# Second layer's two normalises on ScalarE, as scale and shift

### What does this kernel compute?

```python
x = x + tanh(g_xattn[0]) * L0_attention(layernorm(x), ctx)
x = x + tanh(g_ffn[0])   * L0_experts(layernorm(x))            # 16 experts, top 2, and a shared one
x = x + tanh(g_xattn[1]) * L1_attention(layernorm(x), ctx, ctx)
x = x + tanh(g_ffn[1])   * (layernorm(x) @ w_l.T + bias)
```

### What does the change do?

ScalarE normalises as Identity(scale * x + shift), where scale is 1/sqrt(variance + eps) and shift is -mean * scale. GpSimd computes both in three small operations, and each of the two kinds of statistics (mix and residual) has five numbers and semaphores of its own. VectorE's waits on GpSimd in this stage are gone; it waits for ScalarE's earlier normalise of the same kind before it overwrites that kind's numbers.

```diff
+        moments = sb("moments", [P, 2, 5])
...
 # GpSimd
+            def root_shift(kind):
+                ready = (s.mix_stats_ready, s.res_stats_ready)[kind]
+                m = moments[:, kind, :]
+                pool.wait_ge(ready, 1)
+                pool.sem_clear(ready)
+                pool.tensor_scalar(m[:, 2:3], m[:, 1:2], EPS, None, ALU.add).then_inc(s.veps3_ready, 1)
+                pool.wait_ge(s.veps3_ready, 1)
+                pool.sem_clear(s.veps3_ready)
+                pool.tensor_tensor(m[:, 3:4], m[:, 2:3], consts[:, 0:1], ALU.pow).then_inc(s.scale3_ready, 1)
+                pool.wait_ge(s.scale3_ready, 1)
+                pool.sem_clear(s.scale3_ready)
+                pool.tensor_scalar(m[:, 4:5], m[:, 0:1], m[:, 3:4], -1.0, ALU.mult, ALU.mult
+                                   ).then_inc((s.mix_shift_ready, s.res_shift_ready)[kind], 1)
             def turn3(i):
                 if follows(i, 2):
-                    root()
+                    root_shift(0)
                 if follows(i, 4):
                     gather(i + 4)
                 if later(i):
-                    root()
+                    root_shift(1)
                     add_bias(i - 1)
...
 # ScalarE
+            def normalise_mix(i):
+                sc.wait_ge(s.mix_shift_ready, 1)
+                sc.sem_clear(s.mix_shift_ready)
+                if later(i):
+                    sc.wait_ge(s.q3_done, i)
+                sc.activation(xn[:, :], row_tile(i), ACT.Identity, bias=moments[:, 0, 4:5],
+                              scale=moments[:, 0, 3:4]).then_inc(s.xn_ready, 1)
+            def normalise_residual(i):
+                sc.wait_ge(s.res_shift_ready, 1)
+                sc.sem_clear(s.res_shift_ready)
+                if later(i):
+                    sc.wait_ge(s.xf_turned, i)
+                sc.activation(xf, row_tile(i), ACT.Identity, bias=moments[:, 1, 4:5],
+                              scale=moments[:, 1, 3:4]).then_inc(s.normed, 1)
             def turn3(i):
...
                 sc.activation(pr, pr, ACT.Exp, scale=LH ** -0.5).then_inc(s.e3_done, 1)
+                if follows(i, 2):
+                    normalise_mix(i + 2)
                 sc.wait_ge(s.pT_done, i + 1)
                 sc.activation(prT, ps[:, 6, :], ACT.Copy).then_inc(s.prT_ready, 1)
...
                 if follows(i, 1):
                     copy_v(i + 1)
+                if later(i):
+                    normalise_residual(i - 1)
                 sc.wait_ge(s.wo3_done, i + 1)
...
 # VectorE
+            def row_statistics(i, kind):
+                part_statistics(row_tile(i))
+                dve.wait_ge(s.halves_ready, 1)
+                dve.sem_clear(s.halves_ready)
+                dve.bn_aggr(moments[:, kind, 0:2], stats[:, :]).then_inc((s.mix_stats_ready, s.res_stats_ready)[kind], 1)
             def mix(i, n, u):
...
+                    elif later(i):
+                        dve.wait_ge(s.xn_ready, i)
...
-                statistics(row_tile(i))
+                row_statistics(i, 0)
-            def finish_mix(i):
-                root_in()
-                if later(i):
-                    dve.wait_ge(s.q3_done, i)
-                normalise(row_tile(i), xn[:, :], s.xn_ready)
...
             def residual3(i):
                 dve.wait_ge(s.xo3_ready, i + 1)
+                if later(i):
+                    dve.wait_ge(s.normed, i)
...
-                statistics(row_tile(i))
+                row_statistics(i, 1)
-            def finish_residual3(i):
-                root_in()
-                if later(i):
-                    dve.wait_ge(s.xf_turned, i)
-                normalise(row_tile(i), xf, s.normed)
             def turn3(i, n, u):
...
                 dve.tensor_tensor(d3v, d3v, per_head(r3), ALU.mult).then_inc(s.p3_ready, 1)
-                if follows(i, 2):
-                    finish_mix(i + 2)
                 if later(i):
                     residual3(i - 1)
...
                 if later(i, 2):
                     finish(i - 2)
-                if later(i):
-                    finish_residual3(i - 1)
```

More of the change, by code:

```diff
@@ L222, in build @@
         for name in """zeroed small_loaded layer1_loaded shared_loaded iota_done ident_done gates_done gbias_done x_loaded ctx_loaded
-                experts_loaded stats_ready veps_ready rstd_ready a_normed b_normed normed
+                experts_loaded stats_ready veps_ready rstd_ready mix_stats_ready res_stats_ready veps3_ready scale3_ready mix_shift_ready res_shift_ready a_normed b_normed normed
                 late_loaded
@@ L665, in copy_xf, with row_tile @@
                 sc.activation(xfT, ps[:, 5, :], ACT.Copy).then_inc(s.xfT_ready, 1)
+            def row_tile(i):
+                return X[:, bass.ds(i, 1), :].squeeze(1)
+            def normalise_mix(i):
[12 more added lines that the diff above has]
+                              scale=moments[:, 1, 3:4]).then_inc(s.normed, 1)
             def turn3(i):
@@ L689, in _ @@
                 sc.activation(wlT[:, k, :], ps[:, WL_BANKS[k], :], ACT.Copy).then_inc(s.wlT_ready, 1)
+            normalise_mix(0)
+            normalise_mix(1)
             turn3(0)
             turn3(1)
-            with sc.Fori(2, TILES - 1) as i:
+            with sc.Fori(2, TILES - 2) as i:
                 turn3(i)
+            turn3(TILES - 2)
             turn3(TILES - 1)
             copy_xf(TILES - 2)
+            normalise_residual(TILES - 1)
             copy_xf(TILES - 1)
@@ L1087, in turn3 @@
                     finish(i - 2)
-                if later(i):
-                    finish_residual3(i - 1)
             mix(0, 0, 0)
-            finish_mix(0)
             mix(1, 0, 1)
@@ L1095, in _ @@
                 copy_qk(0, m)
-            finish_mix(1)
             turn3(0, 0, 2)
@@ L1105, in _ @@
             finish(TILES - 2)
-            finish_residual3(TILES - 1)
             finish(TILES - 1)
```

### What does the profiler show before the change?

One profiled execution on the slowest core, in us unless ns is written; L12 is line 12 of the kernel. 1 busy time (PEld: TensorE's weight loads), 2 busy tenths in 40 slices (PEclk: granted clock), 3 DMA queues, 4 the chain that ended last, 5 costly groups with the idle time before them and its releaser, 6 DMA issues.

```text
span 974.7 us, 21062 instructions
## 1 busy us (share of the span) xinstructions
PE 860.3 (88%) x7920; PEld 548.1 (56%) x7921; DVE 753.9 (77%) x1080; ACT 262.8 (27%) x473; POOL 259.0 (27%) x347
## 2 busy tenths in 40 slices
PE   4779999999999999999999868999999668899996
PEld 1455666466556556664665556666666354555552
DVE  5778888888888898888888776565555468888873
ACT  1111212112111212121121103444444324454452
POOL 2011011111111110111111215565555134544421
PEclk9779999999999999999999978999999969999999
DMA  6011011101110110000000053444543322332310
GB/s 228 3 64 66 24 43 65 65 0 65 65 54 11 65 65 22 11 32 32 0 22 11 2 187 112 150 129 150 162 140 129 135 76 87 90 113 88 97 43 33
DMA packets 32297, 71.46 MB, mean 73 GB/s; under 512 B 6161, under 2 KB 6289, under 8 KB 32017
## 3 DMA queue, kind: packets, MB, share of 16 engines
q1 hardware_dynamic: 25568, 50.15, 14.7%
q0 software_dynamic: 6400, 20.98, 7.8%
q10 hardware_dynamic: 304, 0.01, 0.0%
HBM read 50.14 MB, written 20.97 MB: 73 GB/s over the span
## 4 chain that ended last, share of the span: by engine, by line
PE 56%; DVE 22%; issue 8%; POOL 7%; DMA 4%; ACT 2%; DVEq 1%; POOLq 0%; SPq 0%; ACTq 0%
PE ps L1113 52%; DVE w_exp L772 4%; PE ps L1117 4%; DVE w_exp L742 3%; DVE stats L703 2%; DMA work<-x_rows,cols 2%; DVE X L1017 2%; POOL rstd L403 2%; POOL work L475 2%; POOL veps L400 2%; DVE X L782 1%; DVE X L778 1%; POOL cols L472 1%; DVE work L720 1%; ACT w_exp L675 1%
## 5 line engine op out<-in xcount | busy, mean ns | idle before, releaser
L1113 PE MATMUL ps<-w_exp,work 128*32 128x256 f32 (+1 forms) x1504 | 207.1, 411 | 14.8 <-DVE w_exp L742 8.2
L772 DVE TENSOR_TENSOR w_exp<-ps,work 128x1024 f32<-128x1024 f32 x128 | 152.8, 1218 | 31.3 <-PE ps L1113 31.2
L1113 PEld LDWEIGHTS ps<-w_exp,work 128*32 128x32 f32 (+1 forms) x1504 | 114.9, 137 | 101.6 <-issue 44.7
L1113 PE MATMUL ps<-w_exp,w_att 64*64 64x256 f32 (+1 forms) x2080 | 143.9, 390 | 11.5 <-ACT w_exp L675 11.5
L742 DVE TENSOR_TENSOR w_exp<-work 128x1024 f32<-128x1024 f32 (+1 forms) x96 | 146.5, 1569 | 4.9 <-ACT work L540 4.9
L1113 PEld LDWEIGHTS ps<-work,w_shared 128*128 128x128 f32 x1024 | 119.7, 196 | 13.1 <-issue 13.1
L1113 PE MATMUL ps<-work,w_shared 128*128 128x128 f32 x1024 | 125.9, 282 | 0.0
L400 POOL TENSOR_SCALAR veps<-mv 128x1 f32<-128x1 f32 x64 | 26.0, 406 | 352.1 <-DVE mv L708 352.1
L1113 PE MATMUL ps<-work 32*128 32x256 f32 (+1 forms) x1152 | 92.5, 392 | 29.2 <-DVE w_exp L772 24.0
L1113 PEld LDWEIGHTS ps<-w_exp,w_att 64*64 64x64 f32 (+1 forms) x2080 | 78.1, 135 | 59.1 <-issue 21.9
L1113 PEld LDWEIGHTS ps<-work 32*128 32x128 f32 (+1 forms) x1152 | 64.7, 189 | 72.3 <-issue 68.1
(11 more groups left out here) (149 smaller groups left out, 1026.9 us busy)
## 6 DMA issues: line engine op xcount, KB each, us to landing
y_slots<-work SPq DMA_DIRECT2D x48, 256.0 KB, 2.8
ctx_t<-in_ctx SPq DMA_DIRECT2D x32, 256.0 KB, 2.6
w_exp<-in_w_gu SPq DMA_DIRECT2D x16, 512.0 KB, 3.8
X<-in_x SPq DMA_DIRECT2D x16, 256.0 KB, 4.0
w_exp<-in_w_dn SPq DMA_DIRECT2D x16, 256.0 KB, 4.4
x_rows<-work SPq DMA_DIRECT2D x16, 256.0 KB, 2.0
out<-w_exp SPq DMA_DIRECT2D x16, 256.0 KB, 2.0
w_shared<-in_w_sgu SPq DMA_DIRECT2D x1, 2048.0 KB, 8.7
```

The source lines that it names most:

```text
L772: dve.tensor_tensor(half_slot(n).rearrange("p (w c t) -> p c w t", w=GW, c=4), ps[:, bank:bank + 2, :].rearrange("p b (h w t) -> p (b h) w ...
L1113: return pe.matmul(out, lhsT, rhs, start=start, stop=stop, **kw)
```

### What were the times without the change?

| | before |
|---|---|
| median of 3 executions | 976.16 us (970.26 to 1451.02) |
| profiled execution: its time | 976.56 us |
| profiled execution: its span | 974.7 us |
| PE busy | 860.3 us (88%) |
| DVE busy | 753.9 us (77%) |
| ACT busy | 262.8 us (27%) |
| POOL busy | 259.0 us (27%) |

### What was expected?

A TensorE-ScalarE circuit was taken to bound the second layer's attention loop: 5.79 + 2.18 + 2.59 + 0.7 + 0.1 = 11.36 us, 0.78 longer. Over 13 turns 10 us, plus about 1 us for GpSimd and tail: 976 + 11 = 987 us, range 976 to 995.

### Did it help?

Run time went up by 2.1%.

The changed kernel takes 992.77 us (991.64 to 994.57), where the kernel before took 973.64 us in the same comparison: a ratio of 1.0213, with a 95% interval of 1.0175 to 1.0251. (The median of before counts one execution of 1451.02 us, which the ratio leaves out as slow, so it is not the quotient of the two medians.) By the ratio the loss is about 21 us; the interval leaves open whether it is over 2%. The profiled execution has a time of 993.17 us and a span of 991.4 us, 16.7 us more than before. This is the head of its page.

The account below looks back on a forecast made before the run.

Parts of the forecast that it names:

- a circuit through TensorE and ScalarE: Second layer's attention loop: this circuit bounds the kernel, VectorE almost as full; turns repeat every 10.58 us.
- Freed time on VectorE: Second layer's attention loop: two normalises leave VectorE, but most of the 1.08 us freed per turn becomes idle time.
- The other way out: If VectorE bounds the turn after all, the freed 1.08 us per turn gives about 964 us; over 2% faster: 0.05.
- The residual's normalise: On ScalarE behind the copies of v, TensorE's turn of xf waits for it: about 0.7 us plus 0.1 hand-over, circuit 11.36.
- The step that failed: On ScalarE the mix's normalise stands in idle time between exponential and copy of the turned probabilities; counted as nothing.
- the slower alternative: Late scale and shift make the mix's normalise hold up the probabilities' copy: 0.8 us in 13 turns, 998 us; over 2% slower: 0.15.

### Why was the prediction right in direction and range, and where it missed?

The prediction was 987 us with a range of 976 to 995, and 0.80 for a change within 2%; measured were 992.77 us and a ratio of 1.0213 (1.0175 to 1.0251). The time lies in the range, the direction was right, and the gain of VectorE was rightly counted as nothing. But the loss, about 21 us by the ratio, is nearer twice the 11 us forecast, and whether it is over 2% the interval leaves open.

**Main cause.** The two normalises were put into places of ScalarE's program that each close a circuit, a chain of waits across the engines that comes back to its own start one turn later; the longer one takes 12.19 us, where a turn took 10.59. It is that of the mix: its normalise stands ahead of the copy of the turned probabilities, which ties the attention of one tile to the mix of the tile two ahead: scores, mix, statistics, three operations of GpSimd, normalise, copy, attended values, output projection, next scores. With only that normalise put behind the copy the turn fell to 11.46 us and the time to 985.21; with it back on VectorE, to 11.37 us and 980.14 us (ratio 1.0086). What is left of the loss is the second circuit, in which TensorE's turn of xf waits for the residual's normalise. With the residual's normalise back on VectorE and the mix's behind the copy, the turn took 10.68 us and the kernel 973.86 us, beside 972.86 before (ratio 1.0019).

**What bound the kernel before.** The prediction began with a circuit through TensorE and ScalarE, read from a turn in which TensorE worked without a break. That turn is the exception: its turn of xf had started late, and in nine of the ten steady turns TensorE waits 0.20 us for VectorE's probabilities, as here in the timeline of the kernel before (start us, us, engine line op, and in brackets the idle time before it and what ended that).

```profile
870.93 0.69 DVE L1078 TENSOR_TENSOR w_exp<-w_exp 128x512 f32<-128x512 f32 x1
...
871.54 0.54 DVE L720 TENSOR_SCALAR xn<-X,mv,rstd 128x512 f32 x1
...
871.77 0.63 PE L1117 MATMUL ps<-ident,w_exp 128*128 128x128 f32 x4 [0.20 <-DVE w_exp L1078]
```

So VectorE's way from the scores' maximum to the probabilities (865.83 to 871.62) was part of what set 10.59 us. The mix's normalise (871.54) comes behind that way, and the residual's ahead of a wait for the scores, so the forecast for the freed time does not hang on this.

**Freed time on VectorE.** The prediction said that most of the 1.08 us taken from VectorE would become idle time, because the next scores come from TensorE. So it was: VectorE's wait for the scores grew from 0.25 to 1.98 us, most of it from the longer turn, and no kernel with a moved normalise had a turn under the 10.59 us of before. (The other way out, 964 us if VectorE bound the turn, was summed wrongly too: 13 turns of 1.08 us are 14 us, which gives 962.)

**The residual's normalise.** The prediction put this circuit at 11.36 us, with about 0.7 for the normalise and, from no row, 0.1 for the hand-over. With the residual's normalise alone on ScalarE the turn was 11.37 us. The mechanism and the total were right, the total with some luck: the normalise itself was 0.81 us, the hand-overs 0.08, and TensorE's part from the turn of xf to the turn of the probabilities 5.72 instead of 5.79. The Trainium skill's page "ScalarE: Activation LUTs", section "What ACT_TABLE_LOAD costs", gives 186 ns + 0.833 ns per element with immediate scale and bias, and about 93 ns more for each operand that is a pointer; with two pointers and 512 elements that is an estimate of 0.80 us. The trace agrees: 0.81 us for both normalises, 0.62 us for the exponential, which has none.

**The step that failed.** "The one of the mix stands in idle time between the exponential and the copy of the turned probabilities, so I count nothing for it." Idle time on an engine says that there is room, not when the operand comes. In the changed kernel the statistics of a mix end at 876.56, GpSimd's three operations at 878.74, the normalise at 879.84; the probabilities were turned at 878.87, but their copy, next behind the normalise, began only at 879.75 (the records of the two overlap by 0.09 us). This step is worth 0.82 us a turn: 12.19 against the 11.37 us of the residual's circuit.

**Luck in the slower alternative.** The prediction named this hold-up as the strongest way to a slower end, with 0.8 us more per turn and 998 us (13 times 0.8 on 987 is 997.4). The hold-up came, and with nearly that size, but 0.8 had no source, and the size has a cause that the prediction lacks. With both normalises in their places and only GpSimd's addition of the bias cut to 8 of 512 columns (so that the output lacks the bias elsewhere), the copy began 0.72 us after the start of the probabilities' turn instead of 1.51, and the turn took 11.40 us, close to the 11.36 forecast without any hold-up. Over the second layer the loss was also spread otherwise than forecast: ten steady turns rather than 13 carry it, 15.7 of the 16.7 us between the profiled executions.

**Why the two are not a sum.** Either normalise alone on ScalarE leaves a turn of 11.4 us (11.40 with the mix's alone, 11.37 with the residual's alone), and the longer circuit sets the turn. Together they give 12.19 because the residual's move lengthens the mix's circuit: GpSimd's bias addition waits for the residual's normalise, comes later, and lies on the mix's first operation, which takes 1.52 us instead of 0.74. With the addition cut to 8 columns the operation took 0.74 us and the turn 11.40. With the mix's normalise on ScalarE behind the copy, and the residual's on VectorE, a turn took 10.68 us, so the mix's normalise costs next to nothing on ScalarE by itself; its place in the order does. For the residual's normalise no other place on ScalarE was tried.

**What stays open.** How much GpSimd's third operation, 0.82 us beside VectorE's residual addition and 0.27 us later in the turn, adds to the mix's circuit was not tried by itself. Nor are the differences of up to 5 us between kernels of equal turns explained. Of the 4.9 us by which two of their profiled executions (the mix's normalise on VectorE, and the short bias addition) differ at the second layer's first scores, 3.6 were there when the last expert rows were written, in stages that the edits don't touch. The profiled executions before and after differ by 16.7 us where the ratio gives about 21, since the profiled one of before, 976.56 us, was among its longer ones (the median of seven others was 971.99); what made it longer is not shown.

### What carries over to other kernels?

Before an operation goes to a less busy engine, look at what stands behind it in that engine's program: its operand's arrival becomes a condition for all of that, and a circuit across engines can close that wasn't there. Work out the arrival time along the whole way of the operand (here statistics, three small operations, a hand-over each) against the time at which the next operation could have started, and put the new one behind the latter if it has slack. Where two moved operations share helpers, price them together: what the one delays can land on the other.

### What did the runs show of the hardware?

A VectorE operation with two tensors in SBUF and a GpSimd operation that reads SBUF ran nearly one after the other. The mix's first operation, recorded from 872.85, ended at 874.37, 0.55 us after GpSimd's bias addition (872.55 to 873.82), and took 1.52 us. With the bias addition cut to 8 of 512 columns it took 0.74, so the addition was what held it. The Trainium skill's page "SBUF — State Buffer" says in the section "Who interferes with whom" that a VectorE instruction with two SBUF inputs contends with a GpSimd instruction that reads SBUF, and in "SBUF: two separate sides" that the one which starts first gets the shared ports and the other fully blocks. The trace agrees for that pair in who waited; of the 0.74 us, 0.55 lie behind the end of the addition.

The other pair was less expected: GpSimd's third operation on 128 x 1 numbers was recorded from 877.92, 0.09 us ahead of VectorE's addition (878.01 to 878.70), and yet it was the one that took longer, 0.82 us until 878.74, where it takes 0.27 later in the turn. By the recorded starts this pair goes against that rule. In the changed kernel's first turn, which has no residual addition, the same operation for the mix also took 0.27 us (793.21 to 793.48), so it is long only beside the addition; no run took the addition away from a steady turn.
